# Sparse experts through sorted rows, and a token-shift folded into the weights, in a tokenizer + RWKV + mixture-of-experts layer

## The edit

1. Routed experts: the router's choice is turned into row numbers (a count of the tokens before, by a triangular matrix on TensorE). GpSimd scatters each token's 384 float16 values (high and low) to its four places in a device buffer sorted by expert. Full tiles of 256 rows of one expert are read back with a transposing transfer, computed, and stored; GpSimd gathers each token's four results, and DVE adds them with their weights. The 32 pairs form chunks of 10, 10, 8 and 4: while one chunk goes through the front part, the tiles of the chunk before are computed. There are 106 + 106 + 88 + 52 = 352 routed tiles and 96 of the shared expert in all, instead of 1,088. The last chunk's 52 tiles come after the last pair's front part.
2. Token shift: `mix` and `1 - mix` are multiplied into two copies of the weights at the start; `x` and its shifted view are multiplied separately and summed in PSUM.
3. The transposes before k, v, r and before the experts are transfers, not TensorE's.
4. Patches, the attention's output product and the down product use float32 operands, with no split.
5. The pairs are no longer a loop but unrolled, with four lanes: patches of pair n+3, front A of n+2, attention W of n+1, router R of n.

```diff
-PE_PLAN = {1: "F.expand0", 2: "T.wrow0 T.wrow1", ...
+CHUNKS = [10, 10, 8, 4]
+SLOT = 256
+NTILE = [(p * PAIR * TOPK + EXP * (SLOT - 1)) // SLOT for p in CHUNKS]
+AHEAD = {"P": 3, "A": 2, "W": 1, "R": 0}
+SLOTS = 30
+DVE_PLAN = {0: "W.m0 W.m1 W.m2 W.z0 W.z1 W.z2", 1: "R.lg R.lmax R.lsh", 2: "A.h1_0 A.st1_0 A.st1_1", ...
+POOL_PLAN = {4: "A.rstd1", 5: "W.t2 W.ev", 15: "R.sc0", 16: "R.sc1", 17: "R.sc2", 18: "R.sc3", 19: "R.sc4", 19.5: "W.rstd2"}
...
-                    dve.tensor_tensor(flat_x(x_lo)[:, c], xraw[:, c], flat_x(x_hi)[:, c], ALU.subtract)
-                    dve.tensor_tensor(two(dT[s]), shifted[s][:, :, 1:SEQ + 1], shifted[s][:, :, 0:SEQ], ALU.subtract)
-                    dve.scalar_tensor_tensor(out=two(mix32[s]), in0=two(dT[s]), scalar=par[:, col:col + 1],
-                    dve.tensor_tensor(mixl[qi % 2][:, :], mix32["A"][:, :], mixh[qi % 2][:, :], ALU.subtract)
...
+# SP: transposes, and the tiles of one expert
+                    sp.dma_start_transpose(dst[:, :, t0:t0 + rows], src[0:rows, t, :]).then_inc(done, 16)
+                sp.dma_start_transpose(xb[k % RING][:, :, :], xs[c % 2][bass.ds(row_at[k], SLOT), :]).then_inc(x_in[k % RING], 16)
+                sp.dma_start(wdb[k % RING][:, :], wd[bass.ds(e, 1)].rearrange("o p d -> p (o d)")).then_inc(w_in[k % RING], 16)
+                sp.dma_start(ys[c % YBUFS][bass.ds(row_at.pop(k), SLOT), :]..., ysb[k % RING][:, :, :].bitcast(I32))
+# POOL: scatter and gather, 4 for each tile of 128 tokens
+                        pool.indirect_dma_start(out=xs[c % 2][:, :], out_offset=at_rows, in_=x2[m % 2][0:rows, t, :], in_offset=None)
+                    pool.indirect_dma_start(out=yg[u % URING][0:rows, j, :].bitcast(I32), out_offset=None, in_=ys[c % YBUFS][:, :], in_offset=at_rows)
+# DVE: the gate of a tile, and the weighted sum of four results
+                dve.scalar_tensor_tensor(out=a32[tile % RING][:, 0:w], in0=banks_of(tile)[1][:, 0:w], scalar=bias,
+                                         in1=silu[tile % 2][:, 0:w], op0=ALU.add, op1=ALU.mult)
+                    dve.scalar_tensor_tensor(out=h, in0=yg[u % URING][0:rows, j, :], scalar=weight[0:rows, m, t * TOPK + j:t * TOPK + j + 1],
+                                             in1=h, op0=ALU.mult, op1=ALU.add)
+# PE: ten products of 256 columns a tile, the shifted k, v, r, and the down product in float32
+                            mm = pe.matmul(ps[rows, v:SEQ], kvr_w[:, blk, v, q, ws], src, start=(i == 0), stop=(i == 9),
+                        mm = pe.matmul(dst[:, 0:w], W[:, blk, we, :].rearrange("p a h -> p (a h)"), src[(0, 1, 2, 0, 1)[blk]],
+                    pe.matmul(dst, a32[tile % RING][:, h * 128:h * 128 + rows], wd_[:, :], start=(h == 0), stop=False, ...)
```

More of the change, by code:

```diff
@@ L120 @@
[L120 to L136, removed]
+TXTS = [(b, lo, hi) for b in range(2) for t0, rows in TILES
+        for lo, hi in [(max(t0, b * SEQ + 1 + NPATCH), min(t0 + rows, (b + 1) * SEQ))] if lo < hi]
+CHUNKS = [10, 10, 8, 4]
+FIRST = [sum(CHUNKS[:c]) for c in range(len(CHUNKS) + 1)]
+SLOT = 256
+NTILE = [(p * PAIR * TOPK + EXP * (SLOT - 1)) // SLOT for p in CHUNKS]
@@ L139, in order_of @@
+for _c in "ge":
+    PARTS[_c + "sel"] = [_c + s for s in ("thr", "gt", "eq", "cnt", "need", "cum", "le", "and", "sel")]
 def order_of(plan):
-    out = {lane: [] for lane in LANES}
-    for st in sorted(plan):
-        for item in plan[st].split():
+    out = {lane: [] for lane in AHEAD}
+    for at_ in sorted(plan):
+        for item in plan[at_].split():
             lane, name = item.split(".")
@@ L146, in order_of @@
     return out
[L149 to L170, removed]
@@ L173, in at @@
[L173 to L184, removed]
+PE_O, ACT_O, DVE_O, POOL_O = (order_of(p) for p in (PE_PLAN, ACT_PLAN, DVE_PLAN, POOL_PLAN))
+def at(order, name, m):
+    return m * len(order) + order.index(name) + 1
+FREED_BY = {"patch0": ("dve", "P", "ylA"), "patchB": ("dve", "P", "ylB"), "logits": ("dve", "R", "lg"), "rank": ("dve", "R", "nxt")}
@@ new lines, with schedule @@
+TILE_LIST, UNIT_LIST = streams()
+E_OF = {}
+for _i, (_at, _kind, _x, _y) in enumerate(TILE_LIST):
+    if _kind == "E":
+        E_OF[_x, _y] = len(E_OF)
+TILE_OF = {(k, x, y): i for i, (_a, k, x, y) in enumerate(TILE_LIST)}
+E_TILES = [(x, y) for _a, k, x, y in TILE_LIST if k == "E"]
+UNIT_OF = {(m, t): i for i, (_a, m, t) in enumerate(UNIT_LIST)}
+RING, URING, YBUFS = 3, 2, 3
+START_AT = -3 * SLOTS
+def schedule(plan, offsets):
+    out = []
+    for n in range(-3, PAIRS):
+        for s in sorted(plan):
+            for item in plan[s].split():
+                lane, name = item.split(".")
+                m = n + AHEAD[lane]
+                if 0 <= m < PAIRS:
+                    out += [(n * SLOTS + s, 0, "lane", lane, part, m) for part in PARTS.get(name, [name])]
+    for what, lag in offsets:
+        if what == "unit":
+            out += [(a + lag, 2, what, i) for i, (a, _m, _t) in enumerate(UNIT_LIST)]
+        elif what in ("chunk", "count", "tables"):
+            out += [(FIRST[c + 1] * SLOTS + lag, -1, what, c) for c in range(len(CHUNKS))]
+        elif what == "load" or what == "keep":
+            keys = [a for a, k, _x, _y in TILE_LIST if k == "E"]
+            first = {x: E_OF[x, 0] for x in range(len(CHUNKS))}
+            for k, (x, y) in enumerate(E_TILES):
+                if what == "load":
+                    a = max(keys[max(k - lag, 0)], (FIRST[x + 1]) * SLOTS) if k >= lag else keys[0] - 1
+                    a = max(a, FIRST[x + 1] * SLOTS + 0.1)
+                else:
+                    a = min(keys[k + lag] if k + lag < len(keys) else 1e9, keys[k] + 8)
+                out.append((a, 1, what, k))
+        else:
+            for i in range(len(TILE_LIST)):
+                j = i + lag
+                a = TILE_LIST[j][0] if j < len(TILE_LIST) else TILE_LIST[-1][0] + 2 * (j - len(TILE_LIST) + 1)
+                a = min(a, TILE_LIST[i][0] + 2 * lag)
+                out.append((a, 1, what, i))
+    return [x[2:] for x in sorted(out, key=lambda x: (x[0], x[1]))]
@@ L185, in build_fusion @@
+def build_fusion(nc, pixels, txt, pos, cls_token, patch_w, wkvr, wo, gate_w, wu, wg, wd, bd, bu, bg, gate_b, gate_bias,
+                 params, onehot, upper, places, out):
     out_rows = out.rearrange("(n b) t c -> n (b t) c", b=2)
@@ L344, in build_fusion @@
[L344 to L359 removed]
+        wfl, ccum, dest = r16("wfl"), r16("ccum"), r16("dest")
@@ new lines, in build_fusion @@
+        summed = sem("summed")
+        BASE_DMAS = 2 + sum(max(t0, b * SEQ) < min(t0 + rows, b * SEQ + 1 + NPATCH) for b in range(2) for t0, rows in TILES)
+        clsT = xn
+        jobs = [(w, s) for s in range(3) for w in ("up", "gt")]
+        S_COUNT, C_COUNT = [], []
+        for _a, k, _x, _y in TILE_LIST:
+            S_COUNT.append((S_COUNT[-1] if S_COUNT else 0) + (k == "S"))
+            C_COUNT.append((C_COUNT[-1] if C_COUNT else 0) + (k == "E"))
+        SET_DVE = ["z_settled", "z_base", "z_cls", "z_x1", "z_x2_0", "z_x2_1", "z_mv1", "z_mv2", "z_up", "z_gt", "z_gw", "z_kvr"]
@@ new lines, in build_fusion @@
+        SET_DVE += [f"{v}{s}{q}" for s in range(3) for q in range(3) for v in ("one", "two")]
+        SET_DVE += [f"lo{s}{v}" for s in range(2) for v in range(2)] + ["glo0", "glo1", "bdlo", "cls0", "cls2", "negw", "wplusu", "minusc"]
+        SET_ACT = [f"hi{s}{v}" for s in range(3) for v in range(2)] + ["ghi0", "ghi1", "ghi2", "bdhi", "decay"]
+        WSET_DVE = [f"lo_{w}{s}" for w, s in jobs if s < 2] + ["m_col", "zp_col", "zn_col", "v_col"]
+        set_big_act, set_big_dve = sem("set_big_act"), sem("set_big_dve")
@@ new lines, in _, with chunk @@
+            row_at = {}
+            def chunk(c):
+                sp.wait_ge(dve_c, C_ORDER * c + C_ORDER)
+                for p in range(2):
+                    sp.wait_ge(spread_out[p], 16 * NT * TOPK * sum(m % 2 == p for m in range(FIRST[c + 1])))
+                if c >= 2:
+                    sp.wait_ge(gate_done, TILE_OF["E", c - 2, NTILE[c - 2] - 1] + 1)
+                for e in range(EXP):
+                    row = sp.value_load(tabs[c][0:1, 2 * MAXT + e:2 * MAXT + e + 1], min_val=0, max_val=DUMP - SLOT)
+                    sp.dma_start(xs[c % 2][bass.ds(row, SLOT), :].rearrange("(p h) d -> p h d", h=2),
+                                 zeros[:, :].unsqueeze(1).to_broadcast([128, 2, ROW])).then_inc(fill_out, 16)
+                sp.wait_ge(fill_out, 16 * EXP * (c + 1))
+                if c == 0:
+                    sp.wait_ge(zero_out, 16 * 2 * SPARE)
@@ new lines, in store @@
+            def store(u):
+                _a, m, t = UNIT_LIST[u]
+                t0, rows = TILES[t]
+                sp.wait_ge(summed, u + 1)
+                sp.dma_start(out_rows[m, t0:t0 + rows, :], hb[u % URING][0:rows, :]).then_inc(o_out[u % URING], 16)
+            sp.wait_ge(set_dve, sq("cls2"))
+            text(0)
+            for i in range(PIECES):
+                pix(0, i)
```

(152 more changed lines are left out.)

1530 lines of the change are left out of this document (757 added, 773 removed), and 9 rows, old and new, of tables (DVE_PLAN, PE_PLAN).

## The computation

```python
# 64 images -> 257 tokens each (256 patches + class), + 32 text tokens: 289 tokens of 192 channels
h = tokens(x); h = concat([h, txt], axis=1)
h = h + attn(layernorm(h)); h = h + ffn(layernorm(h))

def attn(x):
    x_prev = shift(x)                                  # the token before, 0 for the first
    k = (x * mix_k + x_prev * (1 - mix_k)) @ Wk.T      # v the same
    r = sigmoid((x * mix_r + x_prev * (1 - mix_r)) @ Wr.T)
    return (r * wkv(k, v, -exp(time_decay), time_first)) @ Wo.T   # wkv: a running, max-shifted ratio over time

def ffn(xt):                                           # 16 experts, HID = 128
    scores = softmax(xt @ gate_w + gate_b)
    s = scores + bias; keep the 4 of 8 groups with the largest sums
    idx = top_k(s in the kept groups, 4); w = scores[idx] * 2.5; w_full = w at idx, else 0
    up = silu(einsum('td,edh->teh', xt, Wu) + bu); gt = einsum('td,edh->teh', xt, Wg) + bg
    y = einsum('teh,ehd->td', up * gt * w_full[:, :, None], Wd) + w_full @ bd
    return y + (silu(xt @ sWu + sbu) * (xt @ sWg + sbg)) @ sWd + sbd   # the shared expert
```

## Baseline

| what | value |
|---|---|
| time, median of 3 runs | 3697.38 us (3692.8 to 3700.14) |
| the profiled execution: span | 3707.5 us |
| busy: PE / DVE / POOL / ACT | 2958.1 / 3025.1 / 2110.7 / 1888.8 us |
| PE waits for DVE's `a` before `gts` | 233.0 us in 144 waits |
| mean granted TensorE clock | 0.969 |
| DMA | 226.27 MB, mean 61 GB/s, 21.1% of 16 engines |
| chain of waits | DVE 28%, issue 25%, POOL 19%, PE 15%, DMA 6%, ACT 5% |

### One profiled run, no edit

One profiled execution on the slowest core, in us unless ns is written; L12 is line 12 of the kernel. 1 busy time (PEld: TensorE's weight loads), 2 busy tenths in 40 slices (PEclk: granted clock), 3 DMA queues, 4 the chain that ended last, 5 costly groups with the idle time before them and its releaser, 6 DMA issues.

```text
span 3707.5 us, 88219 instructions
## 1 busy us (share of the span) xinstructions
PE 2958.1 (80%) x29024; PEld 2446.4 (66%) x29024; DVE 3025.1 (82%) x6493; ACT 1888.8 (51%) x4397; POOL 2110.7 (57%) x2556
## 2 busy tenths in 40 slices
PE   1588887888887888878888887888888888888878
PEld 1476666666676766766666766776766666666666
DVE  3788878888788888888888788888888888788883
ACT  2355554455554555554555544555545555545553
POOL 0256656566556565556566565565565565565555
PEclk9799999999999999999999999999999999999999
DMA  5122122212122211222121222121222121222112
GB/s 124 33 51 69 54 62 70 61 51 67 54 64 67 62 52 56 63 66 64 50 68 55 61 66 64 49 72 50 66 64 63 52 65 57 64 67 63 37 57 62
DMA packets 115408, 226.27 MB, mean 61 GB/s; under 512 B 14749, under 2 KB 43778, under 8 KB 111063
## 3 DMA queue, kind: packets, MB, share of 16 engines
q1 hardware_dynamic: 114903, 219.97, 21.1%
HBM read 204.53 MB, written 15.39 MB: 59 GB/s over the span
## 4 chain that ended last, share of the span: by engine, by line
DVE 28%; issue 25%; POOL 19%; PE 15%; DMA 6%; ACT 5%; DVEq 1%; ACTq 1%; POOLq 0%; SPq 0%
POOL a L516 10%; POOL a_lo L502 6%; DVE a L953 4%; PE gts L1000 3%; PE ups L1000 3%; DMA wb<-router_rows 3%; PE ysum L1101 3%; PE lanes_ps L1056 3%; DVE nrun L855 2%; DVE ev L858 2%; DMA router_rows<-wrow 2%; PE lanes_ps L1000 2%; DVE xn L799 2%; DVE ev L860 2%; DVE early_buf L813 1%
## 5 line engine op out<-in xcount | busy, mean ns | idle before, releaser
L502 POOL TENSOR_TENSOR a_lo<-a,a_hi 128x289 f16<-128x289 f32 x1088 | 912.4, 840 | 889.0 <-ACT a_hi L651 887.4
L651 ACT ACTIVATE a_hi<-a 128x289 f16<-128x289 f32 x1088 | 484.2, 445 | 1289.9 <-POOL a L516 1238.4
L516 POOL TENSOR_TENSOR a<-a,wb 128x289 f32<-128x289 f32 x1024 | 934.0, 912 | 361.7 <-DVE a L953 251.9
L953 DVE SCALAR_TENSOR_TENSOR a<-gts,par,silu 128x289 f32<-128x289 f32 x1088 | 543.5, 508 | 244.3 <-ACT silu L664 231.0
L1101 PE MATMUL ysum<-dn_h,a_hi 128*128 128x192 f16 (+1 forms) x3264 | 683.8, 237 | 63.6 <-POOL a_lo L502 63.2
L1101 PE MATMUL ysum<-dn_l,a_hi 128*128 128x192 f16 (+1 forms) x3264 | 681.6, 237 | 0.0
L1101 PE MATMUL ysum<-dn_h,a_lo 128*128 128x192 f16 (+1 forms) x3264 | 681.0, 236 | 0.0
L664 ACT ACTIVATE silu<-ups,par 128x289 f32<-128x289 f32 x1088 | 539.2, 496 | 194.9 <-PE ups L1000 159.8
L1000 PE MATMUL gts<-XAh,gt_Ah 128*128 128x289 f16 x1088 | 320.7, 295 | 234.1 <-DVE a L953 233.0
L1101 PEld LDWEIGHTS ysum<-dn_h,a_hi 128*128 128x128 f16 x3264 | 332.2, 102 | 127.4 <-POOL a_lo L502 87.0
L1000 PE MATMUL ups<-XAh,up_Ah 128*128 128x289 f16 x1088 | 319.6, 294 | 41.8 <-DVE masked L919 21.6
(11 more groups left out here) (218 smaller groups left out, 7837.5 us busy)
## 6 DMA issues: line engine op xcount, KB each, us to landing
wb<-router_rows SPq DMA_DIRECT2D x512, 289.0 KB, 3.3
scan_buf<-in_pixels SPq DMA_DIRECT2D x32, 1303.1 KB, 9.7
out<-h_mid SPq DMA_DIRECT2D x128, 96.0 KB
out<-h_mid SPq DMA_DIRECT2D x32, 49.5 KB
early_buf<-in_wd SPq DMA_DIRECT2D x1, 1536.0 KB, 7.2
base<-in_txt SPq DMA_DIRECT2D x64, 24.0 KB, 2.6
router_rows<-wrow SPq DMA_DIRECT2D x32, 36.1 KB, 1.6
early_buf<-in_wu SPq DMA_DIRECT2D x2, 512.0 KB, 6.3
```

The costliest lines, as they stand in the source:

```text
L502: pool.tensor_tensor(a_lo[(pp + e) % 2][:, b * SEQ:(b + 1) * SEQ], a32[(34 * pp + s) % 4][:, :], a_hi[(pp + e) % 2][:, b * SEQ:(b + 1) * S ...
L516: pool.tensor_tensor(a32[(34 * pp + s) % 4][:, :], a32[(34 * pp + s) % 4][:, :], wb[x % RING][:, b * SEQ:(b + 1) * SEQ], ALU.mult).then_in ...
L651: act.activation(a_hi[(pp + e) % 2][:, b * SEQ:(b + 1) * SEQ], a32[(34 * pp + s) % 4][:, :], ACT.Copy)\
L953: dve.scalar_tensor_tensor(out=a32[(34 * pp + s) % 4][:, :], in0=gts[:, s % 2, 0:SEQ], scalar=par[:, PBG + e:PBG + e + 1], in1=silu[s % 2] ...
```

## Forecast, written ahead of the run

VectorE was taken to bound the kernel: 3025 - 340 - 700 + 480 = about 2,460 us busy, at an 85% share of the span 2,900 us. The range was 2,500 to 3,500 us.

## On the chip

The kernel now needs 14.7% more time.

The kernel with the change takes 4243.76 us (median of 4 runs, 4239.14 to 4248.04) against 3697.74 us: 1.1475 times the time of the kernel before (95% interval 1.1454 to 1.1495). It is 546 us slower.

The account below looks back on a forecast made before the run.

Parts of the forecast that it names:

- VectorE's sum: VectorE's busy time in the kernel after: 3025 - 340 - 700 + 480 = about 2,460 us.
- The gates: On VectorE, the gate's 543.5 us become 448 operations of mostly 256 columns, about 200 us, so 340 less.
- the weighted sums: Added on VectorE: 640 weighted sums of 192 columns at about 0.35 us each, 220 us.
- the same 82% share: VectorE's busy share of the span carried over from the kernel before: 3,000 us; put at 85%: 2,900 us.
- a loop through GpSimd: Slots' loop through PE, ACT, DVE and POOL; dropping GpSimd's products (912.4 us for `a_lo` alone) should loosen it, share 85%.
- the last 52 tiles: At the kernel's end, 52 tiles and their sums come with nothing left to hide them; no time given.
- The way to slower: 1,280 indirect transfers on GpSimd: at 3.3 us each 4,220 us, kernel about 4,400; at 1.5 us hidden; slower: 0.11.
- The transposing transfers: Some 670 on SP's one queue, named beside the indirect transfers as a way to slower; no row prices them.

## Review

### Why the prediction was wrong

**What was forecast.** The forecast was 2,900 us (2,500 to 3,500), faster with a chance of 0.88. The measured time is 4243.8 us, 14.75% more than 3697.7 us.

**The main cause of the measured outcome.** The new kernel does less work on every engine and waits for more. Each pair's steps now pass in a ring through queues that work in order, and the routed tiles pass through a single issuer. Changes of order in two queues and one more buffer, with no work removed, took 457 us of the 546 us away. The norm's reciprocal root placed before 16 of the 20 scatters on GpSimd gave 274 us (3969.7 us). SyncE's queue, freed of two waits ahead of the transposing loads, gave 228 us (4015.7 us). With the places of the rows also computed earlier, which gave nothing, the kernel took 3786.7 us. Giving 704 small weight transfers from SyncE to ScalarE took it to 3691.4 us, level with the kernel before (0.9969 times). The loss is thus accounted for by the order and the load of the queues. Without it the new kernel is no faster, either; what would make it faster is open.

**VectorE's sum.** The forecast put VectorE at about 2,460 us busy. It is 1985.7 us: the direction was right and the decrease forecast too small by 474 us. The gates took 208 us for 200 forecast, the weighted sums 278 for 220. What was missed is that steps which stayed also got shorter. The attention's steps went from 914 to 635 us and the scaling in the two norms (`xn`) from 306 to 156 us, together 429 us. Products and sums on 289 columns took 0.58 to 0.86 us in the kernel before (2.0 to 3.0 ns a column) and are now done on 867 columns in 1.06 us (1.2 ns a column). One of these sums kept its 289 columns; its line before and after:

```profile
L831 DVE SCALAR_TENSOR_TENSOR k<-k,negw,mrun 128x289 f32<-128x289 f32 x96 | 68.7, 715 | 3.4
...
L866 DVE SCALAR_TENSOR_TENSOR wk<-wk,negw 128x289 f32<-128x289 f32 x96 | 43.3, 505 | 0.0
```

So a part of the gain is not the longer rows.

**The step that failed.** From that sum the forecast went to the time by a share: "at the same 82% share the span is 3,000 us", then 85%, since a loop through GpSimd went away. The share was 47%. The 82% belonged to one steady loop of 34 like slots; the new kernel has stretches with different limits, in which VectorE is at 54%, 52%, 51%, 43% and 27%. Even in its first ten pairs, with no routed tile at all, a pair took 91 us while VectorE was busy for 54% (512.57 us of 943 us). The forecast asked how full VectorE was, and not which step waits for which. The step that it left out was the root behind the scatters: taken out from there, it brought a pair to 72 us. What holds a pair near there, in the trace of the kernel of 3786.7 us, is a chain of VectorE (29.5 us of a 72.9 us period), PE (19.8), ScalarE (13.2) and SyncE's transposes (6.7), which no run took apart.

**The tail.** The forecast named the last 52 tiles, "with nothing left to hide them", and gave them no time. From the last pair's norm to the end 730 us pass, 17% of the span, at 27% of VectorE. Sorting by groups of pairs makes two stretches without overlap: the first has no routed tile, the last has hardly anything else. The last one's 52 tiles also have 13,312 rows for the 9,248 that four pairs can fill. With the two waits taken out of SyncE's queue the stretch was 597 us. In the kernel with all changes of order (3786.7 us) it was 622 us, and 552 us once the weights were issued by ScalarE.

**The way to slower.** It was priced at 4,400 us by 3.3 us for each of 1,280 indirect transfers, with a low chance. The time came near by luck, for the reason was another: one takes 1.26 us on GpSimd, 1,613 us in all, less than the 1.5 us at which the forecast let them hide. What cost was that 20 of them stood in one row before a step that the next pair needs. They do not hide wholly either: with three of four gathers left out, the kernel of 3786.7 us gained 123 us, 70 of them in the tail. The transposing transfers were named beside them, with no price; their issuer was indeed one of the two limits. The Trainium skill, "Perfetto Trace Analysis", section "DMA Optimizations", says that balancing transfers over the engines that can issue them may help where generating their descriptors is the bottleneck; the move to ScalarE agrees, with 95 us.

**TensorE.** It was not what held the kernel, as forecast. Its busy time fell only from 2958.1 to 2556.1 us, in part because its granted clock fell from 0.969 to 0.746: five products of 256 columns took 1.25 us in most of the tail, where the clock was mostly at the lower of its two levels (0.61 on average), and 0.81 us or less where it had risen. Filling its waits with idle products raised the tail's clock from 0.66 to 0.77 and left the time at 3788.0 us (3786.7 us without). In the tail the clock followed from the waits. In the pairs these products hardly raised it, so a small part of the clock there stays open. The Trainium skill, "Perfetto Trace Analysis", section "Matmul Optimizations", says that the engine's power scales with its use; the clock of the two tails, 0.66 without the idle products and 0.77 with them, agrees.

### What to carry to other kernels

A busy share read from one steady loop does not carry over to a kernel with another structure. After a rewrite, draw for one period which step waits for which, with the in-order queue that it sits in, and sum that ring before summing any engine. Look at what stands in front of a short step that the next round needs; moving one 1.2 us operation of each pair ahead of 16 scatters was worth 274 us here. Count the issuing time of a queue as of an engine, and give stretches that overlap with nothing (a first group without consumers, a last one without producers) a time of their own.

### What the runs showed of the hardware

- An indirect transfer of 128 rows of 768 bytes held GpSimd for 0.96 us (scatters) or 0.98 us (gathers), with 0.30 us to the next in a row, in the kernel after.
- A transposing load of 256 rows x 384 float16 took SyncE 1.23 us to issue. The reads of two table entries into registers before it took about 1.5 us, and 0.7 to 1.0 us when one entry was read by another engine. With five more transfers a tile cost the queue 5.4 us without a wait.
- VectorE's two-operand steps in SBUF took 2.0 to 3.0 ns a column on 289 columns while GpSimd was busy 57% of the time, mostly with products in SBUF, and 1.2 ns on 867 columns when those were gone. The sum that kept its 289 columns went from 715 to 505 ns. No run put GpSimd's work back alone, so that it is the cause is not shown. The Trainium skill, "SBUF — State Buffer", section "Who interferes with whom", states that a VectorE instruction with two SBUF inputs contends with a GpSimd instruction that reads SBUF; the 715 and 505 ns agree.
